# Attention scores as 64-row matmuls in two halves of the array, two heads in each

### What is the reference?

```python
def _L1_xattn_ref(q, k, v, wq, bq, wk, bk, wv, bv, wo, bo):     # q = layernorm(x), k = v = ctx
    def proj(x, w, bias):
        y = x @ w + bias
        return y.reshape(b, -1, H, DK).transpose(0, 2, 1, 3)
    qh, kh, vh = (proj(q, wq, bq), proj(k, wk, bk), proj(v, wv, bv))
    scores = jnp.einsum('bhqd,bhkd->bhqk', qh, kh) / np.sqrt(DK).astype(jnp.float32)
    attn = jax.nn.softmax(scores, axis=-1)
    out = jnp.einsum('bhqk,bhkd->bhqd', attn, vh)
    out = out.transpose(0, 2, 1, 3).reshape(b, s, D)
    return out @ wo + bo
...
x = x + _L0_xattn_ref(...); x = x + _L0_ffn_ref(...)
x = x + _L1_xattn_ref(...); x = x + _L1_ffn_ref(...)
x = x + _L2_xattn_ref(...); x = x + _L2_ffn_ref(...)            # L2 with a mask of keys
x = x + _L3_xattn_ref(...); x = x + _L3_ffn_ref(...)            # L3 with rms-normed q and k
```

### Which lines change?

The stack of keys on the 128 partitions becomes two halves of 64 rows, one for each pair of heads of the group: each half holds the 16 feature rows of its two heads four times. A unit, now two groups times one pair of heads, is made by two matmuls of 64 rows and 200 columns, one for each group, into the two halves of its bank; those of two units with different halves of the array are issued in turn (`ORDER_IN_SLOT`). The query stack is half as wide, 1600 to 800 elements in a partition. The keys of a half batch are loaded by 8 DMAs into 16 partitions each instead of 4 into 32, with the same bytes. The low part of the keys now lies in every second block of 32 partitions, and is made by one operation over all 128 partitions, which writes `raw - 1*high` or `raw + 0*high` by a column of -1 and 0 (`k.lows`), in place of a subtraction on the upper 64 partitions.

```diff
--- before.py
+++ after.py
@@ -166,8 +166,10 @@
             dve.wait_ge(made, 1)
             ch = Chain(dve, made)
             ch.n = 1
-
-            ch.done(dve.tensor_reduce(k.groupmask[:, :], k.headmask[:, :].rearrange("p (g j) -> p j g", j=GH), X, ALU.add))
+            for quarter in range(4):
+                ch.go(dve.memset(k.lows[32 * quarter:32 * quarter + 32, :], -1.0 * (quarter % 2)))
+
+            ch.done(dve.tensor_reduce(k.groupmask[:, :], k.headmask[:, :].rearrange("p (g j) -> p j g", j=2), X, ALU.add))
             ch.done(dve.tensor_reduce(k.first[:, :], k.inhead[:, :, :], X, ALU.add))
             ch.done(dve.tensor_tensor(k.ident2[:, :], k.ident[:, 0:E2], k.ident[:, E2:2 * E2], ALU.add))
             ch.done(dve.tensor_scalar(k.negident[:, :], k.ident[0:H, 0:H], -1.0, None, ALU.mult))
@@ -497,6 +499,7 @@
 VC = GROUPS * PAIRS * PC
 UNITS = KT * GROUPS
 SPAN = 3
+ORDER_IN_SLOT = ((0, 0), (1, 0), (0, 1), (1, 1), (2, 0), (2, 1))
 SLOTS = UNITS // SPAN
 NP = 6
 
@@ -736,9 +739,11 @@
 
         def load_keys(sp, b, half):
             for part in range(4):
-                sp.dma_start(kraw[32 * part:32 * part + 32, half, :].rearrange("p (g s) -> p g s", g=GROUPS // 2),
-                             store.keys[layer][b][64 * half:64 * half + 64].rearrange("(g p) s -> p g s", g=GROUPS // 2))\
-                    .then_inc(k_in[half], 16)
+                for p in range(PAIRS):
+                    to = 64 * p + 16 * part
+                    keys = store.keys[layer][b][64 * half:64 * half + 64].rearrange("(g p) s -> p g s", g=GROUPS // 2)
+                    sp.dma_start(kraw[to:to + 16, half, :].rearrange("p (g s) -> p g s", g=GROUPS // 2),
+                                 keys[16 * p:16 * p + 16]).then_inc(k_in[half], 16)
 
         def load_values(sp, b):
             j = b % 2
@@ -767,15 +772,15 @@
             pool.memset(stack[:, :, :, :].bitcast(F32), 0.0).then_inc(cleared, 1)
             pool.wait_ge(cleared, 3)
             for n in range(2):
-                pool.tensor_copy(stack[:, n, :, :].rearrange("p g (r m c) -> p g r m c", r=2, m=2)[:, :, :, n, :],
-                                 k.ident[:, :].rearrange("p (g c) -> p g c", g=GROUPS).unsqueeze(2)
-                                 .to_broadcast([128, GROUPS, 2, 32])).then_inc(stack_made, 1)
+                pool.tensor_copy(stack[:, n, :, :].rearrange("k g (p r m c) -> k (g p) r m c", p=PAIRS, r=2, m=2)[:, :, :, n, :],
+                                 k.ident[:, :].rearrange("k (a c) -> k a c", c=16).unsqueeze(2)
+                                 .to_broadcast([128, GROUPS * PAIRS, 2, 16])).then_inc(stack_made, 1)
 
         qrep = c.sb("qrep", [128, GROUPS, B, SQ], F32R)
         qmax = c.sb("qmax", [128, B])
         prod = c.sb("prod", [128, B])
         bvrep = c.sb("bvrep", [128, SQ])
-        qstack = c.sb("qstack", [128, 2, H, SQ], F32R)
+        qstack = c.sb("qstack", [128, 2, GROUPS, 2, SQ], F32R)
         probs = c.sb("probs", [128, NP, SPAN * GQ])
         qhigh = c.sb("qhigh", [128, NT], F32R)
         qlow = c.sb("qlow", [128, NT], F32R)
@@ -891,11 +896,11 @@
                         pe.wait_ge(v_in[j], 16 * (b // 2) + 16)
                 pe.wait_ge(exped, b * SLOTS + (4 * t + 3) // SPAN + 1)
                 for g in range(GROUPS):
-                    u = 4 * t + g
+                    u, e = 4 * t + g // 2 * 2 + p, g % 2
                     last = pe.matmul(numer[32 * g:32 * g + PC, p * 2 * SQ:(p + 1) * 2 * SQ],
                                      v[0:rows(t), j, t, (2 * g + p) * PC:(2 * g + p + 1) * PC],
                                      probs[0:rows(t), (b * SLOTS + u // SPAN) % NP,
-                                           (u % SPAN) * GQ + p * 2 * SQ:(u % SPAN) * GQ + (p + 1) * 2 * SQ],
+                                           (u % SPAN) * GQ + e * 2 * SQ:(u % SPAN) * GQ + (e + 1) * 2 * SQ],
                                      start=(t == 0 and p == 0), stop=(t == KT - 1), skip_group_check=True)
                 if p == PAIRS - 1:
                     last.then_inc(mixed, 1)
@@ -909,11 +914,12 @@
                     pe.wait_ge(row_ready, b + 1)
                 for h in range(H):
                     pe.wait_ge(max_free, b * H + h + 1)
-                    g = h // GH
+                    g, p = h // GH, h % GH // 2
+                    half = slice(64 * p, 64 * p + 64)
                     for a, m in KCHUNKS:
                         at = (h % 2) * 1536 + a
-                        last = pe.matmul(score[0:SQ, at:at + m], qstack[:, j, h, :],
-                                         kstack[:, j, g * SK + a:g * SK + a + m], start=True, stop=not masked)
+                        last = pe.matmul(score[0:SQ, at:at + m], qstack[half, j, g, h % 2, :],
+                                         kstack[half, j, g * SK + a:g * SK + a + m], start=True, stop=not masked)
                         if masked:
                             last = pe.matmul(score[0:SQ, at:at + m], batchrow[:, 0:SQ], droprows[:, a:a + m],
                                              start=False, stop=True)
@@ -927,15 +933,21 @@
                 j, n = b % 2, b * SLOTS + s
                 if n >= 2:
                     pe.wait_ge(exped, n - 1)
-                for i in range(SPAN):
-                    t, g = divmod(s * SPAN + i, GROUPS)
+                for i, e in ORDER_IN_SLOT:
+                    t, pair, p = (s * SPAN + i) // GROUPS, (s * SPAN + i) % GROUPS // 2, (s * SPAN + i) % 2
+                    g, half = 2 * pair + e, slice(64 * p, 64 * p + 64)
+                    last = pe.matmul(slot_ps[:, n % 2, i, e * 2 * SQ:(e + 1) * 2 * SQ],
+                                     kstack[half, j, g * SK + t * 128:g * SK + (t + 1) * 128], qstack[half, j, g, :, :],
+                                     start=(not shifted or e == 0), stop=not shifted, skip_group_check=shifted)
+                for i in range(SPAN if shifted else 0):
+                    t, pair, p = (s * SPAN + i) // GROUPS, (s * SPAN + i) % GROUPS // 2, (s * SPAN + i) % 2
                     to = slot_ps[:, n % 2, i, 0:GQ]
-                    last = pe.matmul(to, kstack[:, j, g * SK + t * 128:g * SK + (t + 1) * 128],
-                                     qstack[:, j, g * GH:(g + 1) * GH, :], start=True, stop=not shifted)
-                    if shifted:
-                        last = pe.matmul(to, k.ones[0:H, :], shift[:, g * GH:(g + 1) * GH, :], start=False, stop=not masked)
-                        if masked:
-                            last = pe.matmul(to, droprows[:, t * 128:(t + 1) * 128], batchrow[:, :], start=False, stop=True)
+                    last = pe.matmul(to, k.ones[0:H, :],
+                                     shift[:, :, :].rearrange("h (c e p j) q -> h c e p j q", e=2, p=2, j=2)[:, pair, :, p, :, :],
+                                     start=False, stop=not masked, skip_group_check=True)
+                    if masked:
+                        last = pe.matmul(to, droprows[:, t * 128:(t + 1) * 128], batchrow[:, :], start=False, stop=True,
+                                         skip_group_check=True)
                 last.then_inc(scored, 1)
 
             def batches(shifted):
@@ -988,7 +1000,7 @@
             norm.act(act)
 
             def high_keys(half):
-                act.wait_ge(k_in[half], 64)
+                act.wait_ge(k_in[half], 128)
                 act.copy(kstack[:, 0, half * KHALF:(half + 1) * KHALF], kraw[:, half, :]).then_inc(k_high, 1)
 
             if normed:
@@ -1076,15 +1088,16 @@
             dve.tensor_copy(bvrep[:, :], cols[:, 1:2].to_broadcast([128, SQ])).then_inc(prod_ready, 1)
 
             def high_keys(b, half):
-                dve.wait_ge(k_in[half], 64 * b + 64)
+                dve.wait_ge(k_in[half], 128 * b + 128)
                 if half == 0 and b >= 2:
                     dve.wait_ge(scored, (b - 1) * SLOTS)
                 dve.tensor_copy(kstack[:, b % 2, half * KHALF:(half + 1) * KHALF], kraw[:, half, :]).then_inc(k_high, 1)
 
             def low_keys(b, half):
                 dve.wait_ge(k_high, 2 * b + half + 1)
-                low = kstack[64:128, b % 2, half * KHALF:(half + 1) * KHALF]
-                dve.tensor_tensor(low, kraw[64:128, half, :], low.bitcast(F32), ALU.subtract).then_inc(k_low, 1)
+                both = kstack[:, b % 2, half * KHALF:(half + 1) * KHALF]
+                dve.scalar_tensor_tensor(both, both.bitcast(F32), k.lows[:, 0:1], kraw[:, half, :],
+                                         ALU.mult, ALU.add).then_inc(k_low, 1)
 
             def block_queries(b):
                 j = b % 2
@@ -1092,9 +1105,9 @@
                     dve.wait_ge(rep_act, (b // BG + 1) * GROUPS)
                 if b >= 2:
                     dve.wait_ge(scored, (b - 1) * SLOTS)
-                dve.tensor_tensor(qstack[:, j, :, :].rearrange("p (g j) q -> p g j q", j=GH),
-                                  qrep[:, :, b, :].unsqueeze(2).to_broadcast([128, GROUPS, GH, SQ]),
```

(7 more changed lines are left out.)

### What does the profiler show before the change?

The page is one execution under the profiler, slowest core; times in us unless marked ns, Lnnn a source line. Parts: engine busy times, 40 slices in busy tenths (PEclk is TensorE's granted clock), DMA queues, the critical chain, the costliest instruction groups (busy, mean ns, idle before and its releaser), DMA issues. The chain is left out here.

```text
span 2295.7 us, 42545 instructions
## 1 busy us (share of the span) xinstructions
PE 2101.0 (92%) x16862; PEld 1369.4 (60%) x16862; DVE 1300.8 (57%) x1812; ACT 1455.2 (63%) x1817; POOL 228.6 (10%) x302
## 2 busy tenths in 40 slices
PE   5978989979889689999958999998988999998999
PEld 3655946747649356666645666665646666665554
DVE  4753343434434567766567877864457766754233
ACT  2335356545563588888847888885438888886431
POOL 1015042230330400000010000000010000000000
PEclk9989989989999889999979999998998999998999
DMA  5878256355472687787328778731028788742000
GB/s 189 281 260 304 86 199 245 122 201 192 161 264 80 188 203 183 184 196 181 90 59 195 184 182 200 178 95 49 1 46 194 183 190 187 185 101 75 2 6 8
DMA packets 119594, 351.73 MB, mean 153 GB/s; under 512 B 20129, under 2 KB 54815, under 8 KB 118911
## 3 DMA queue, kind: packets, MB, share of 16 engines
q1 hardware_dynamic: 105614, 321.36, 51.3%
q0 software_dynamic: 13776, 27.54, 4.0%
HBM read 257.58 MB, written 91.23 MB: 152 GB/s over the span
## 5 line engine op out<-in xcount | busy, mean ns | idle before, releaser
L1025 ACT ACTIVATE a_probs<-a_score 128x1200 f32<-128x1200 f32 x768 | 857.9, 1169 | 154.1 <-PE a_score L933 154.1
L933 PE MATMUL a_score<-a_qstack,a_kstack 128*128 128x400 f32 x2304 | 552.1, 372 | 14.1 <-issue 8.7
L933 PEld LDWEIGHTS a_score<-a_qstack,a_kstack 128*128 128x128 f32 x2304 | 379.8, 190 | 184.4 <-issue 137.2
L895 PE MATMUL a_numer<-a_probs,a_v 128*18 128x200 f32 (+1 forms) x9216 | 470.7, 335 | 0.0
L895 PEld LDWEIGHTS a_numer<-a_probs,a_v 128*18 128x18 f32 (+1 forms) x9216 | 228.3, 97 | 184.0 <-issue 88.0
L1087 DVE TENSOR_TENSOR a_kstack<-a_kraw,a_kstack 64x2888 fp32r<-64x2888 f32 x96 | 303.8, 3165 | 8.8 <-ACT a_kstack L992 5.8
L1082 DVE CAST a_kstack<-a_kraw 128x2888 fp32r<-128x2888 f32 x90 | 149.9, 1665 | 34.0 <-DMA a_kraw<-keys 23.3
L1095 DVE TENSOR_TENSOR a_qstack<-a_qrep,k_groupmask 128x1600 fp32r<-128x1600 f32 x48 | 87.5, 1824 | 109.6 <-PE a_score L933 109.1
L2262 ACT ACTIVATE f_hidden<-f_ph,f_b 128x400 f32<-128x400 f32 x128 | 75.7, 593 | 89.1 <-PE f_ph L2182 81.7
L1927 ACT ACTIVATE f0r_hidden<-f0r_ph 128x512 f32<-128x512 f32 x112 | 66.9, 597 | 95.4 <-PE f0r_ph L1842 95.2
L1842 PEld LDWEIGHTS f0r_ph<-f0r_xsT,f0r_w 128*128 128x128 f32 x896 | 112.2, 192 | 19.6 <-DVE f0r_w L1993 4.8
(11 more groups left out here) (358 smaller groups left out, 2729.4 us busy)
## 6 DMA issues: line engine op xcount, KB each, us to landing
a_kraw<-keys SPq DMA_DIRECT2D x384, 361.0 KB, 6.2
values<-kv_vst SPq DMA_DIRECT2D x32, 1296.0 KB
a_v<-values SPq DMA_DIRECT2D x48, 864.0 KB, 6.0
keys<-kv_made SPq DMA_DIRECT2D x48, 722.0 KB
l0a_ctxT<-in_ctxT SPq DMA_DIRECT2D x16, 722.0 KB
kv_ctxT<-in_ctxT SPq DMA_DIRECT2D x16, 722.0 KB, 6.1
l0a_ctx<-in_ctx SPq DMA_DIRECT2D x16, 704.0 KB
l0a_mask<-in_mask_BxSxS_ik SPq DMA_DIRECT2D x16, 564.1 KB
```

The lines of the kernel that those rows point to most:

```text
L895: last = pe.matmul(numer[32 * g:32 * g + PC, p * 2 * SQ:(p + 1) * 2 * SQ], v[0:rows(t), j, t, (2 * g + p) * PC:(2 * g + p + 1) * PC], prob ...
L933: last = pe.matmul(to, kstack[:, j, g * SK + t * 128:g * SK + (t + 1) * 128], qstack[:, j, g * GH:(g + 1) * GH, :], start=True, stop=not s ...
L1025: act.activation(probs[:, n % NP, :].rearrange("p (g q) -> p g q", g=SPAN), slot_ps[:, n % 2, :, 0:GQ], ACT.Exp, scale=HSCALE).then_inc(ex ...
```

### How fast was the old version?

| | us |
|---|---|
| median of 3 runs | 2280.49 |
| lowest and highest | 2278.1, 2283.79 |
| span of the profiled execution | 2295.7 |
| PE busy in the span | 2101.0 (92%) |
| ACT busy | 1455.2 (63%) |
| DVE busy | 1300.8 (57%) |
| score matmuls of the three attentions, first to last start | 816.9 to 2070.2 |

### What was predicted before the run?

In the attentions TensorE, slightly ahead, and ScalarE alternate as the bound; the change would leave ScalarE bounding. Freeing 105 of ScalarE's 154.1 us of waiting gave 2280 - 105 = 2175 us, 8 times in 10 between 2135 and 2275.

### Faster or slower?

Run time went up by 5.3%.

The changed kernel takes 2400.15 us (median of 4 runs, 2386.31 to 2412.28) against 2279.3 us before: a ratio of 1.0527, 95% interval 1.0496 to 1.0558. It is 121 us slower. The span of the profiled execution is 2394.7 us, and the mean granted clock of TensorE in it is 0.919, against 0.954 before.

What follows compares the result with a forecast made beforehand.

Steps and rivals of the forecast that it cites:

- the doubled issues of the key loads: Key loads of the attentions: twice as many issues have a whole batch to hide in; no time was added for them.
- The overlap of the halves: Score matmuls on TensorE: if two in different halves overlap, a slot's six cost about four times 0.1 us, not three times 0.2.
- The prediction's way to a slower kernel: Score matmuls: no overlap, each held by its weight load at 0.13 us; 768 slots add 138 us, 2418 us; slower 0.13.
- The gain of 105 us: ScalarE's wait for score matmuls in the attentions: at most 154.1 us freed, 105 counted, as gaps at batch starts stay.
- TensorE's round of two slots: Score and mix matmuls in the attentions: a round falls from 2.6 to about 2.2 us, so ScalarE at 2.24 bounds it.
- the query stack's halving: VectorE's query stack, 87.5 us and off the path, halves.
- the low keys: VectorE's low keys keep their 3165 ns, as a free size of 2888 stays.

### Why was the prediction wrong?

The forecast was 2175 us, faster by 105; the kernel took 2400.15 us, slower by 121.

**The main cause: where the key loads land.** The prediction said that the doubled issues of the key loads have a whole batch to hide in. It looked at the issues and at the bytes, and not at the partitions that a DMA writes. The change loads the keys into 16 neighbouring partitions at a time instead of 32. With only that done to the kernel before, it took 2407 us instead of 2279, 128 us more: this alone gives the whole loss. With as many DMAs of the same size into 32 partitions it took 2276 us, so neither the number nor the size is at fault. With the whole change and 16 partitions 4 apart it took 2240 us: in the changed kernel the place costs 160 us. The step that failed is the one that let the loads pass as unchanged; in the trace before, their engines were busy 78.4% from 900 to 1000 us, moving 185 GB/s, so a rate of 130 to 150 GB/s had no room.

The Trainium skill bears on this: SBUF - State Buffer, section "Door 1: The DMA port swizzle", says that a DMA's rate depends on how many of 16 ports its partitions reach, and that bits 2 to 4 and bit 6 of the partition number choose the port; partitions 0 to 15 reach four, 0 to 31 eight. By that rule the changed loads reach four ports, the old ones eight, and the loads with 16 partitions 4 apart eight. The runs agree with it in all three: 2400 us, 2244 (the changed kernel with the old loads, whose keys then stand in the wrong rows) and 2240. The ports themselves show in no trace.

**How a slow load becomes lost time.** The keys of the next batch are made by VectorE while this batch is worked off. In the changed kernel VectorE waited 151.4 us for them instead of 23.3, and ScalarE's wait for scores rose from 154.1 to 252.3 us. But TensorE itself waited only 18.7 us before score matmuls for the finished keys. More of its idle time stood for "issue", with nothing in the profile to wait for: 34.3 us before score matmuls and 31.2 us before `mix` matmuls. One such stop, in TensorE's timeline, and the stretches around it:

```profile
956.60 1.32 PE L900 MATMUL a_numer<-a_probs,a_v 128*18 128x200 f32 x21
...
960.19 0.85 PE L900 MATMUL a_numer<-a_probs,a_v 36*18 36x200 f32 x11 [2.27 <-issue]
```

```profile
956.00:957.90 1.90, 1.90 (x31) 0.99 (x30) 0.00 (x0) 1.56 (x2) 0.00 (x0) 1.00 1.13 173
957.90:960.20 2.30, 0.03 (x5) 0.01 (x2) 0.00 (x0) 0.67 (x1) 0.00 (x0) 1.00 1.01 153
960.20:962.00 1.80, 1.80 (x23) 1.27 (x22) 0.85 (x2) 0.23 (x1) 0.00 (x0) 0.85 0.99 148
```

(Columns of the second: stretch, length, busy time of PE, PEld, DVE, ACT and POOL, granted clock, DMA share, GB/s.) With the partitions spread, these waits are 14.3 us before score matmuls and none before `mix`, so they come with the busy DMA engines. The trace shows what they end with. The same 16 DMA engines also carry a queue of instructions, in packets of 16384 bytes, 123 of them from 800 to 2180 us. There are 30 stops of over 0.5 us for "issue" at these two groups of matmuls, 65.5 us together, and each of the 30 ends 1.4 to 1.9 us after such a packet was through (here it ran from 956.82 to 958.42 us, and the matmul started at 960.19). The four stops of the kernel with spread partitions end in the same way, 1.3 to 1.7 us behind one. One such packet comes in 11 us or so, so that this is no chance: by its timing TensorE stood for its own next instructions. That these packets came late because they queue behind the loads of keys is argued and not shown, as the profile does not tell when one was asked for.

After such a stop the granted clock is below 1.00, here 0.85. The mean clock of 0.919 follows from the loads and does not come from the 64-row matmuls: in the kernel before with nothing but its loads narrowed it fell to 0.935, and with the whole change and spread partitions it is 0.951. Against that last kernel, TensorE's stops for "issue" are 51 us more (65.5 against 14.3), its wait for finished keys 19 us more (18.7 against none), and its same 19166 matmuls are busy for 60 us more (2083.5 against 2023.2), as a lower clock makes them. Together that is 130 of the 157 us between the two profiled spans (2394.7 and 2237.5). In the kernel before with only its loads narrowed the way is another: there TensorE waited 63.3 us, instead of 5.7, for VectorE's last step of the batch ahead, which stands in VectorE's order behind its wait for the keys.

**The overlap of the halves: right.** The prediction took two matmuls in different halves for the time of one, and a slot's six for four times 0.1 us instead of three times 0.2. By single starts in the traces, a slot that runs alone in the kernel with spread partitions has its matmuls start at 0, 0.20, 0.31 and 0.42 us, in pairs where both halves have one left; the 128-row ones of the kernel before follow each other at 0.18 us. With all twelve of a round forced into one half they took 1.51 us, with both halves and nothing to wait for 0.84 to 0.85. So the overlap is there, and a step is 0.11 us. The prediction's way to a slower kernel, no overlap and 0.13 us each, was priced at 2418 us. That this lies near the measured 2400 is luck, since the halves do overlap. Forced into one half, the changed kernel with the old loads took 2425 us, and that this meets the 2418 is luck too: a batch went from 20.84 us in the kernel before to 22.5, which is 80 us over 48 batches, and most of the rest is 54 us in the first batches of the attentions, where the granted clock was 0.50.

The Trainium skill, TensorE: Matmul & The Clock Gate, section "The mechanism" of its part on row and column tiling, says that a weight load overlaps matmuls in flight only where their row groups differ. The traces fit it as far as matmuls in the other half come free. Whether it is the weight load that makes the 0.11 us within one half was not tried by itself.

**The gain of 105 us: mis-sized, it is 38.** The prediction let TensorE's round of two slots fall from 2.6 to 2.2 us and took ScalarE, at 2.24, as the bound. TensorE's own work did fall: in a round in which nothing waits, twelve scores in 0.85 us and three `mix` steps in 1.14 make 1.99. But ScalarE still waits 120.4 us, 34 less than before. In the kernel before, plain rounds took 2.43 and 2.60 us by turns, which is 5.03 for four slots:

```profile
952.81 1.36 PE L933 MATMUL a_score<-a_qstack,a_kstack 128*128 128x400 f32 x6
...
955.24 1.53 PE L933 MATMUL a_score<-a_qstack,a_kstack 128*128 128x400 f32 x6
...
957.84 1.35 PE L933 MATMUL a_score<-a_qstack,a_kstack 128*128 128x400 f32 x6
```

The timelines of TensorE and ScalarE in the whole change with spread partitions show what holds it now:

```profile
954.79 0.69 PE L941 MATMUL a_score<-a_qstack,a_kstack 64*128 64x200 f32 x6
955.67 0.69 PE L941 MATMUL a_score<-a_qstack,a_kstack 64*128 64x200 f32 x6 [0.19 <-ACT a_probs L1039]
956.29 1.21 PE L902 MATMUL a_numer<-a_probs,a_v 128*18 128x200 f32 x24
957.44 1.07 PE L941 MATMUL a_score<-a_qstack,a_kstack 64*128 64x200 f32 x12
```

```profile
953.39 4.37 ACT L1039 ACTIVATE a_probs<-a_score 128x1200 f32<-128x1200 f32 x4 [0.41 <-PE a_score L941]
958.16 2.23 ACT L1039 ACTIVATE a_probs<-a_score 128x1200 f32<-128x1200 f32 x2 [0.41 <-PE a_score L941]
```

Now TensorE waits for a free slot of banks (955.67), then writes it, runs three `mix` steps of 1.15 us, and only then scores the next slot, which ScalarE gets at 958.16: 2.49 us after 955.67. ScalarE had two slots in hand, and they were done 0.41 us before that. With two slots of banks each side waits for the other in turn, and the sum of either alone isn't reached. Four slots take 4.77 us (958.16 - 953.39), 1.19 for one, and the first rounds of a batch, with the last batch's tail and the output product, take more. A batch went from 20.84 us (960.27 - 939.43 between like rounds before) to 19.95 (960.03 - 940.08), and 48 times the difference is 43 us, near the 38 measured. At the prediction's 1.15 us for a slot it would be 18.4 us. The term that was mis-sized is the part of ScalarE's 154.1 us of waiting that would go: 105 forecast, 34 measured. That a third slot of banks would bring the rest is argued from the timeline and was not tried.

**Right as forecast:** the query stack's halving is off the path, and the low keys keep their cost (3224 ns against 3165).

### What carries over to other kernels?

When a layout changes, look at the destination of every load, not only at its bytes and its number of DMAs: in this case 16 neighbouring partitions against 16 partitions 4 apart were 2400 against 2240 us. When the DMA engines are busy for more than three quarters of a stage, price the loads before the matmuls. And where two engines hand a pair of buffers to and fro, count the round trip from a freed buffer to the next full one, not only each engine's sum; to test whether things overlap, choose a control that has no overlap at all, and compare stretches in which nothing waits.

### What did the runs show of the hardware that I had not expected?

- DMAs of 180.5 KB, with others in flight, land in a median of 8.8 us in 16 neighbouring partitions, in 4.4 us in 32, and in 3.7 us in 16 partitions 4 apart. The last loads take the least of the DMA engines: their queue was busy for 46.9% of 2237.5 us, or 1049 us, against 51.3% of 2295.7 us, or 1178 us, with the 32 neighbouring ones of the kernel before.
- A 64-row matmul of 200 columns with a new weight load starts 0.11 us after the one before it in the same half, and one in the other half starts beside it within 0.01 us: twelve take 1.51 us in one half and 0.84 to 0.85 in two.
- TensorE stood 30 times, 65.5 us in all, by the timing for its own instructions, while the loads of keys kept the DMA engines busy. Each stop ended 1.4 to 1.9 us after a packet of 16384 bytes of the instruction queue; with the loads mended there were 4 stops, 14.3 us.
